# A relational graph layer pair with an expert feed-forward: five of 313 edge chunks per layer fetched by SyncE row by row

## The diff under test

Chunks 62, 122, 182, 242 and 302 of each layer are no longer gathered by GpSimd. SyncE reads their source indices from SBUF into registers, eight at a time, and issues one DMA for each of the 128 rows, with the row's address from a register, into one of two extra buffers; a buffer is refilled when the chunk two before it has been summed. The ring and GpSimd's waits count the other 308 chunks. ScalarE issues the writes of the second table and of the output that SyncE issued. SyncE's loads of weights and its clearing of slots are put between the fetches.

```diff
+SINGLE = (62, 122, 182, 242, 302)
+GATHERED = tuple(c for c in range(CHUNKS) if c not in SINGLE)
+PLACE = {c: n for n, c in enumerate(GATHERED)}
+INDICES = 8
...
+        single = sb("single", [P, 2, D])
+        single_src = sb("single_src", [1, len(SINGLE) * P], I32)
...
+            def fetch_rows(l, i):
+
+                if i >= 2:
+                    sp.wait_ge(L[l]["summed"], SINGLE[i - 2] + 1)
+                for p0 in range(0, P, INDICES):
+                    sp.load(registers, single_src[0:1, i * P + p0:i * P + p0 + INDICES])
+                    for p, reg in enumerate(registers):
+                        row = sp.snap(reg, min_val=0, max_val=N - 1)
+                        sp.dma_start(single[p0 + p:p0 + p + 1, i % 2, :], table[l][bass.ds(row, 1), :])\
+                          .then_inc(L[l]["single"][i % 2], 16)
+
             sp.wait_ge(consts, 1)
-            for b in range(NK):
-                sp.wait_ge(L[0]["evicted"], b + 1)
-                sp.dma_start(block_rows(table[1], b), f_rows[0:rows_of(b), b, :]).then_inc(L[1]["table_in"], 16)
...
+            sp.wait_ge(L[0]["hot"], 1)
+            sp.wait_ge(single_src_in, len(SINGLE) * 16)
+            sp.wait_ge(L[0]["table_in"], 6 * 16)
+            for i in range(len(SINGLE)):
+                fetch_rows(0, i)
...
+                clear_slots(i)
+
+            sp.wait_ge(L[1]["table_in"], NK * 16)
+            for i in range(len(SINGLE)):
+                fetch_rows(1, i)
+                if i < EXPERTS - len(SINGLE):
+                    clear_slots(len(SINGLE) + i)
...
-                for c in range(CHUNKS):
-                    if c == 0:
+                for n, c in enumerate(GATHERED):
+                    if n == 0:
...
-                    elif c >= RING and c % CLAIM == 0:
-                        pool.wait_ge(S["summed"], min(c + CLAIM, CHUNKS) - RING)
+                    elif n >= RING and n % CLAIM == 0:
+                        pool.wait_ge(S["summed"], GATHERED[min(n + CLAIM, len(GATHERED)) - 1 - RING] + 1)
                         pool.sem_inc(S["claimed"], 1)
-                    gather(l, c)
+                    gather(l, c, n % RING)
...
                 nc.scalar.activation(f_rows[:, b, :], block_sum[b % 2], ACT.Relu).then_inc(S["evicted"], 1)
+                if not nth:
+                    act.wait_ge(S["evicted"], b + 1)
+                    act.dma_start(block_rows(table[1], b), f_rows[0:rows_of(b), b, :]).then_inc(L[1]["table_in"], 16)
+
+            def send_rows(b):
+
+                act.wait_ge(L[1]["evicted"], b + 1)
+                act.dma_start(block_rows(out, b), x_rows[0:rows_of(b), b, :]).then_inc(over_out, 16)
...
-                    pe.wait_ge(S["slot"][c % RING], (c // RING + 1) * 16)
+                    if c in SINGLE:
+                        i = SINGLE.index(c)
+                        pe.wait_ge(S["single"][i % 2], (i // 2 + 1) * P * 16)
+                    else:
+                        pe.wait_ge(S["slot"][PLACE[c] % RING], (PLACE[c] // RING + 1) * 16)
...
+                    if c in SINGLE:
+                        sum_chunk(S, c, single[:, SINGLE.index(c) % 2, :])
+                    else:
+                        sum_chunk(S, c, ring[:, PLACE[c] % RING, :])
```

More of the change, by code:

```diff
@@ L243, in build @@
         edges_in, gate_in, bias_in, gnn_bias_in = sem("edges_in"), sem("gate_in"), sem("bias_in"), sem("gnn_bias_in")
+        single_src_in = sem("single_src_in")
         x_in = [sem(f"x_in{i}") for i in range(4)]
@@ L264, in build @@
                 evicted=s("evicted"), table_in=s("table_in"), slot=[s(f"slot{q}") for q in range(RING)],
+                single=[s("single0"), s("single1")],
                 hot=s("hot"), summed=s("summed"), added=s("added"), zeroed=s("zeroed"), folded=s("folded"),
@@ L350, in load_w2 @@
                              .rearrange("a (t c) d -> c (a t) d", c=128)).then_inc(w2_in, 16)
-            sp.wait_ge(consts, 1)
-            for b in range(NK):
-                sp.wait_ge(L[0]["evicted"], b + 1)
-                sp.dma_start(block_rows(table[1], b), f_rows[0:rows_of(b), b, :]).then_inc(L[1]["table_in"], 16)
[L356 to L363, removed]
+            for i, c in enumerate(SINGLE):
+                sp.dma_start(single_src[:, i * P:(i + 1) * P], io["src"][c * P:(c + 1) * P].rearrange("(a e) -> a e", a=1))\
+                  .then_inc(single_src_in, 16)
@@ new lines, in clear_slots @@
+            def clear_slots(i):
+                for j in range(0, SLOT_TILES, 2):
+                    sp.dma_start(disp[i * SLOTS:(i + 1) * SLOTS, :].rearrange("(p j) d -> p j d", j=SLOT_TILES)
+                                 [:, j:j + 2, :], empty_rows[0:SLOT_TILE, :, :]).then_inc(disp_empty, 16)
+            registers = [sp.alloc_register(f"row{i}") for i in range(INDICES)]
+            def fetch_rows(l, i):
[7 more added lines that the diff above has]
+                          .then_inc(L[l]["single"][i % 2], 16)
@@ L364, in _ @@
+            sp.wait_ge(consts, 1)
+            sp.wait_ge(L[0]["hot"], 1)
[3 more added lines that the diff above has]
+                fetch_rows(0, i)
+                if i < H:
+                    load_weights(1, i)
+                elif i == H:
                     sp.dma_start(gate_w[:, :, :], io["L0_ffn_gate_w"].rearrange("(h c) e -> c h e", c=128))\
@@ L367, in _ @@
                                  .to_broadcast([P, EXPERTS])).then_inc(gate_in, 16)
-                elif b == 3 + EXPERTS:
+                elif i == H + 1:
                     load_w1(0)
                     load_w2(0)
-            for b in range(NK):
-                sp.wait_ge(L[1]["evicted"], b + 1)
-                sp.dma_start(block_rows(out, b), x_rows[0:rows_of(b), b, :]).then_inc(over_out, 16)
+                clear_slots(i)
[4 more added lines that the diff above has]
+                    clear_slots(len(SINGLE) + i)
             def slot_part(e, first, last):
@@ L448, in _, with gather @@
                                    ALU.subtract, ALU.mult).then_inc(rows_ready_p, 1)
-            def gather(l, c):
+            def gather(l, c, q):
                 pool.indirect_dma_start(
-                    ring[:, c % RING, :], None, table[l],
+                    ring[:, q, :], None, table[l],
                     bass.IndirectOffsetOnAxis(ap=src_rows[:, c:c + 1], axis=0),
-                ).then_inc(L[l]["slot"][c % RING], 16)
+                ).then_inc(L[l]["slot"][q], 16)
             for l in range(2):
                 S = L[l]
-                for c in range(CHUNKS):
-                    if c == 0:
+                for n, c in enumerate(GATHERED):
+                    if n == 0:
                         pool.wait_ge(src_ready, 1)
@@ L475, in _ @@
                                 pool.sem_inc(S["claimed"], 1)
-                            gather(l, c)
+                            gather(l, c, c % RING)
                     pool.wait_ge(again[l]["rows_out"], NK * 16)
@@ L608, in _ @@
                                 clear(S, b)
+                    for b in range(NK - 2) if l == 1 else ():
+                        if u == finish_after(b) + 3:
+                            send_rows(b)
                     if l == 1 and u == 60:
@@ L624, in _ @@
                     route(LATE_BATCH)
+                    for b in range(NK - 2, NK):
+                        send_rows(b)
                 passes = passes_of(act)
@@ L634, in _ @@
                     act.wait_ge(L[1]["table_in"], NK * 16)
+                    for i in range(2):
+                        act.wait_ge(L[1]["single"][i], P * 16)
                     if l == 1:
@@ L728, in _, with sum_chunk @@
             pe.wait_ge(bias_copied, 1)
-            def sum_chunk(S, c, q):
+            def sum_chunk(S, c, rows_in):
                 for h in range(H):
-                    last = nc.tensor.matmul(chunk_sum[c % SUMS][:, h, :], ring[:, q, h * 128:(h + 1) * 128],
+                    last = nc.tensor.matmul(chunk_sum[c % SUMS][:, h, :], rows_in[:, h * 128:(h + 1) * 128],
                                             hot[:, c % HOTS, :], start=True, stop=True)
@@ L811, in sum_group @@
                 for u in range(count):
-                    pe.wait_ge(S["slot"][u], fills[u >= LAST_CHUNKS] + 16)
+                    less = u < LAST_CHUNKS and u >= len(GATHERED) % RING
+                    pe.wait_ge(S["slot"][u], fills[u >= LAST_CHUNKS] + (0 if less else 16))
                     pe.wait_ge(S["hot"], chunks + (u + 1))
                     pe.wait_ge(S["added"], chunks + (u + 1 - SUMS))
-                    sum_chunk(S, u, u)
+                    sum_chunk(S, u, ring[:, u, :])
             for l in range(2):
@@ L823, in _ @@
                         pe.wait_ge(S["added"], c + 1 - SUMS)
-                    sum_chunk(S, c, c % RING)
+                    if c in SINGLE:
+                        sum_chunk(S, c, single[:, SINGLE.index(c) % 2, :])
+                    else:
+                        sum_chunk(S, c, ring[:, PLACE[c] % RING, :])
```

## What the kernel has to compute

```python
# x (2500, 256), src, dst, edge_type (40000,), dst sorted; 8 edge types, 8 experts
def rgcn_layer(x, W, self_w, b):
    xW = jnp.einsum('ni,rio->rno', x, W)
    msg = xW[edge_type, src]                          # one row per edge
    agg = jax.ops.segment_sum(msg, dst, num_segments=2500)
    return agg + x @ self_w + b
h = layernorm(x)
x = x + rgcn_layer(relu(rgcn_layer(h, W1, self_w1, b1)), W2, self_w2, b2)
x = x + ffn(layernorm(x))     # top-1 of 8 experts, 256 -> 1024 -> 256, capacity 391 tokens each
```

## Baseline

| | |
|---|---|
| median of 3 runs | 1064.13 us (1060.37 to 1065.79) |
| profiled execution | 1061.06 us, span 1059.3 us |
| busy share of the span: PE, PEld, DVE, ACT, POOL | 85%, 73%, 55%, 20%, 62% |
| mean granted TensorE clock | 0.932 of full speed |
| DMA | 133.40 MB, mean 126 GB/s |

### Profiler output for the unedited kernel

One profiled execution on the slowest core, in us unless ns is written; L12 is line 12 of the kernel. 1 busy time (PEld: TensorE's weight loads), 2 busy tenths in 40 slices (PEclk: granted clock), 3 DMA queues, 4 the chain that ended last, 5 costly groups with the idle time before them and its releaser, 6 DMA issues.

```text
span 1059.3 us, 16356 instructions
## 1 busy us (share of the span) xinstructions
PE 902.2 (85%) x5192; PEld 774.8 (73%) x5192; DVE 586.8 (55%) x1733; ACT 217.0 (20%) x321; POOL 661.0 (62%) x705
## 2 busy tenths in 40 slices
PE   1598898898889999798989898989989955999992
PEld 1477787777768677577777787778778745999992
DVE  6643455445446444154555566456655433789994
ACT  4001101101101101101111121013113013566561
POOL 3677777777777777177777777777777731031223
PEclk9888999999889999859989999999999966999996
DMA  8335645545464334133434334333333412645630
GB/s 264 117 106 156 188 140 152 167 142 154 132 189 117 111 112 114 36 104 112 111 102 117 112 111 115 110 110 110 115 112 110 148 67 77 185 148 163 189 92 19
DMA packets 71789, 133.40 MB, mean 126 GB/s; under 512 B 17156, under 2 KB 46625, under 8 KB 71696
## 3 DMA queue, kind: packets, MB, share of 16 engines
q0 software_dynamic: 33264, 87.09, 28.6%
q1 hardware_dynamic: 38068, 44.69, 13.4%
q10 hardware_dynamic: 363, 0.48, 0.2%
HBM read 113.09 MB, written 22.48 MB: 128 GB/s over the span
## 4 chain that ended last, share of the span: by engine, by line
PE 30%; POOL 10%; DMA 8%; issue 7%; DVE 3%; DVEq 1%; ACT 0%; POOLq 0%; ACTq 0%
POOL ring L451 10%; DMA ring<-table,src_rows 7%; PE bank L733 7%; PE bank L763 5%; PE bank L880 4%; PE bank L881 4%; PE bank L882 4%; DVE accum L1087 1%; PE bank L751 1%; PE bank L753 1%; PE bank L782 1%; PE bank L904 1%; PE bank L889 1%; PE bank L774 1%; DMA slot_rows<-dispatched 0%
## 5 line engine op out<-in xcount | busy, mean ns | idle before, releaser
L451 POOL DMA_INDIRECT ring<-table,src_rows x626 | 595.6, 951 | 218.4 <-issue 197.4
L733 PEld LDWEIGHTS bank<-hot,ring 128*128 128x128 f32 x2504 | 373.8, 204 | 172.9 <-DMA ring<-table,src_rows 127.3
L733 PE MATMUL bank<-hot,ring 128*128 128x112 f32 x2504 | 417.7, 295 | 83.0 <-DMA ring<-table,src_rows 65.1
L1087 DVE TENSOR_TENSOR accum<-bank,accum 128x224 f32 x626 | 245.2, 392 | 377.6 <-PE bank L733 341.5
L763 PE MATMUL bank<-weights,accum 128*128 128x256 f32 x1280 | 380.5, 396 | 0.2 <-DVE accum L1087 0.2
L763 PEld LDWEIGHTS bank<-weights,accum 128*128 128x128 f32 x1280 | 210.8, 198 | 7.6 <-DVE accum L1087 0.4
L1083 DVE TENSOR_SCALAR hot<-key_iota,key 128x112 f32<-128x112 f32 x626 | 181.2, 292 | 0.1
L498 POOL DMA_INDIRECT out<-y_out,slot_info x32 | 35.9, 1120 | 136.5 <-DVE y_out L1284 129.5
L566 ACT ACTIVATE accum<-empty_rows 128x2048 f32<-128x2048 f32 x37 | 70.6, 1909 | 182.0 <-PE bank L763 182.0
L556 ACT ACTIVATE turned_rows<-bank 128x256 f32<-128x256 f32 x40 | 15.3, 382 | 238.3 <-PE bank L742 238.3
L561 ACT ACTIVATE rows<-bank 128x256 f32<-128x256 f32 x20 | 7.7, 384 | 247.8 <-PE bank L763 247.8
(11 more groups left out here) (160 smaller groups left out, 616.6 us busy)
## 6 DMA issues: line engine op xcount, KB each, us to landing
w_raw<-in_L_ffn_w SPq DMA_DIRECT2D x16, 1024.0 KB, 6.5
ring<-table,src_rows POOLq DMA_INDIRECT x626, 2.8
dispatched<-empty_rows SPq DMA_DIRECT2D x16, 393.5 KB
weights<-in_L_gnn_W SPq DMA_DIRECT2D x4, 1024.0 KB, 7.6
slot_rows<-dispatched SPq DMA_DIRECT2D x8, 392.0 KB
slot_res<-dispatched SPq DMA_DIRECT2D x8, 392.0 KB
table<-rows SPq DMA_DIRECT2D x19, 128.0 KB
out<-rows SPq DMA_DIRECT2D x19, 128.0 KB
```

What stands on the lines that cost most here:

```text
L451: pool.indirect_dma_start(ring[:, c % RING, :], None, table[l], bass.IndirectOffsetOnAxis(ap=src_rows[:, c:c + 1], axis=0),).then_inc(L[l] ...
L733: last = nc.tensor.matmul(chunk_sum[c % SUMS][:, h, :], ring[:, q, h * 128:(h + 1) * 128], hot[:, c % HOTS, :], start=True, stop=True)
L1087: return V.tensor_tensor(at, chunk_sum[u % SUMS].rearrange("c h (r n) -> c h r n", r=R), at, ALU.add)
```

## Forecast, written ahead of the run

GpSimd's gathers were taken to set the pace in both layers, provided SyncE keeps up: 1064.1 - 12.5 is 1051.6 us, plus 1.4 us for small waits gives 1053 us, range 1046 to 1083 us.

## Measured

Run time went down by 1.1%.

The changed kernel takes 1050.41 us (1049.77 to 1051.07) against 1062.33 us of the kernel before on the same chip: 11.9 us less, a ratio of 0.9886 with a 95% interval of 0.9863 to 0.9910. The time is 2.6 us under the forecast of 1053 us. The profiled execution took 1051.07 us, its span is 1049.3 us.

What follows compares the result with a forecast made beforehand.

Steps and rivals of the forecast that it cites:

- Twelve and a half microseconds off GpSimd's chain: Both graph layers: five gathers fewer per layer at 1.253 us each take 6.3 us off GpSimd, 12.5 us in all.
- TensorE follows: Both graph layers: TensorE's chunk matmuls wait for gathers, and its idle time should cover a pace 1.6% faster.
- small losses: Whole kernel, no place named: 1.4 us added for small waits.
- SyncE keeps up: SyncE between two of its chunks: 128 rows fit in 74 us, 0.58 us a row; likelier 50 to 60 us.
- the nearest rows: SyncE's profile: 1 KB loads at 0.56 us, a register-addressed load at 0.59 us together; 128 rows then take 72 to 76 us.
- little register work: SyncE's fetch: a plain issue of 0.39 us with little added for registers makes 50 to 60 us.
- The strongest way to the other side: SyncE's fetches: 0.65 us a row, 83 us each, 9 us late each time; some 1130 us; chance of slower 0.35.
- Moving the writes costs about nothing: Table and output writes on ScalarE: they are few and ScalarE mostly waits, so the move costs about nothing.

## Afterwards

### Why the prediction was right

The forecast was 1053 us (1046 to 1083), and the kernel took 1050.41 us. The main cause is GpSimd's chain of issues: each gather holds it for 1.25 us, 0.95 us busy and 0.30 us of issue in which it waits for no other engine, and the change takes ten gathers off that chain. With those ten given back to GpSimd and the rest of the change kept, the gain was gone (1063.42 us against 1061.03 us).

The forecast started from 1064.1 us and took 11.1 us off; the measured gain is 11.9 us, 9.6 to 14.6 us by the interval of the ratio. Of the 2.6 us by which the time is under the forecast, 1.8 us are the start, since the kernel before measured 1062.33 us with one run more.

- **Twelve and a half microseconds off GpSimd's chain: right.** The forecast took 1.253 us for each of ten gathers. From first to last gather the layers take 5.7 and 6.2 us less, and the last gather comes 12.1 us earlier. The run with the ten given back has a ratio to the kernel before of 1.0013 (0.9999 to 1.0027): all of the gain was theirs. With ten more left out altogether the kernel took 1038.91 us, 22.1 us under the kernel before, so the price held for twenty.
- **TensorE follows: right, except at the very end.** The forecast held that TensorE's idle time lets it keep up with the faster gathers. Its chunk matmuls still wait for gathers (68.0 us in all, 65.1 before). In the last 19 chunks of the second layer before, and the last 12 after, it runs behind the gathers, and there its own work and VectorE's set the time: the chain of waits has no gather after the one of chunk 293 before and of chunk 300 after. Chunk 302, the last of those moved, lies in that stretch. Of 12.1 us at the last gather 10.0 us arrive at the experts' first read in the profiled executions. The forecast had 1.4 us for small losses and did not say where.
- **SyncE keeps up: right, and it was the open question.** SyncE has 74 us of gathers for the 128 rows of a chunk, 0.58 us a row. The forecast found 0.56 to 0.59 us in the nearest rows, called them upper bounds, and guessed 50 to 60 us for a fetch. It took 67.6 us: a plain issue is cheaper than assumed (0.225 us against 0.39), but the register work around it (0.41 us from row to row) and the loads of indices (0.79 us for eight) are dearer than its "little register work", 0.53 us a row together. In layer 1 the fetches start 71.0 to 73.2 us apart against 74 us of gathers, a margin of 1 to 4%, and TensorE never waits for a fetched row. So the side was right and the size lay between the two estimates; that the two misses went opposite ways is luck, and the forecast's chance of 0.35 for slower says how open it was.
- **The strongest way to the other side is real.** The forecast named a SyncE that falls further behind with each fetch, at 0.65 us a row, and put the kernel then at some 1130 us. With six fetched chunks per layer, 50 apart, a fetch takes as long as with five, but the gathers between only 61 us, and the kernel took 1152.12 us in one run: TensorE waited 155.2 us for rows. The 1130 us, for a row 0.07 us too dear, had the right size for such a miss. The two buffers and the ring do not absorb a lag that grows with each fetch.
- **Moving the writes costs about nothing: nearly right.** With the writes of table and output moved to ScalarE alone, without any fetch, the kernel took 1064.34 us against 1061.03 us, 0.3% more (1.0018 to 1.0047). The last gather came at 836.47 us, as before (836.58); the loss lies behind it. There the clock granted to TensorE fell to 0.66 on the mean for 5 us after a wait of 0.90 us for VectorE, which made VectorE's next load of registers 1.6 us late, and that load took 0.5 us longer: 2.1 of the 2.3 us between the profiled executions. In the changed kernel's trace the clock did not fall there. Why it fell, and whether this is the whole of the 3.3 us between the medians, stays open.

Between 110 and 420 us the DMA share was 0.48 in the kernel before and 0.47 after, and a gather landed in 2.8 us in both, so the gain is not one of bandwidth. The Trainium skill, in "DMA: Bandwidth & Descriptors", section "Issuing engines are not separate DMA queues", says that DMAs started by several engines run on the same 16 DMA engines and that spreading them saves only the sequencers' time to start them, which it calls usually small beside the DMA itself. The unchanged DMA share is in line with the first half, though no run here tests it; as to the second, the time to start them, 1.25 us a gather on GpSimd against 2.8 us from issue to landing, was the bound itself here.

### What to carry to other kernels

When an engine's row says that its idle time ends with "issue", count its instructions: while the engines behind it wait for them, each one moved elsewhere is worth its full period, as long as the engine that takes it over finishes between two uses. Work out that second chain from the period of its whole loop, with loads of registers and address work in it, not from the duration of its DMA alone; here that was 0.53 us against 0.225 us. And check the margin before adding one more: at 71 us of 74 the kernel gains 12 us, at 71 of 61 it loses 90.

### What had not been expected of the hardware

- A DMA of one 1 KB row with its address from a register took SyncE 0.225 us to issue, less than the 0.39 us of a 1 MB load, and 0.41 us from one row to the next.
- Loading eight registers from SBUF took SyncE 0.79 us at the median (0.69 to 3.46 us in 160 loads); sixteen of them are about a fifth of a fetch.
- VectorE's load of ten registers stands in the chain of waits just behind the last gather, before and after (start us, us):

```profile
838.32 2.28 DVEq L1205
```

```profile
827.85 2.89 DVEq L1260
```

It took 0.6 us longer after the change, and is a part of the 2.1 us that are lost behind the last gather. With only the writes moved, and no fetches, it took 2.79 us, so the fetches are not needed for this; what causes it was not tried.
